# Moving the softmax reciprocal to GpSimd, the high half of the probabilities to ScalarE, and half of the ternary comparisons to GpSimd, in a four-layer attention kernel

## The chip, the cores and the metric

The kernel runs on one core of one Trainium2 chip. The metric is the time of one execution on the device, in microseconds (us).

## The reference

The model has four layers. Each adds a cross attention and then a feed-forward part to the running activations, which are 2 batches of 256 tokens with 512 features:

```python
x = x + tanh(g_xattn[l]) * xattn_l(layernorm(x), ctx)
x = x + tanh(g_ffn[l])   * ffn_l(layernorm(x))
```

Layers 0, 2 and 3 have a softmax attention. Layer 0 has 32 query heads and 8 groups of keys and values, head width 128, 512 keys, and rotary positions. Layer 3 has the same heads, RMS norms on queries and keys, and 768 keys (the context and the tokens). Layer 2 is a low-rank attention of 16 heads of width 32 over 512 keys. All of them compute

```python
probs = softmax(scores)          # exp(scores - max) / sum
out   = probs @ values
```

Layer 2's feed-forward part uses ternary weights, which need two comparisons of each weight:

```python
wq = clip(round(w / scale), -1, 1) * scale    # w > scale/2 minus w < -scale/2
```

## The kernel before

The kernel is one hand-ordered program: each engine has its own list of instructions, and semaphores join the lists. Sums of products that need more than 16-bit accuracy are built from two halves: a tensor is split into a high half (rounded to f16) and a low half (what is left, also f16), and each product is three matmuls (high by high, high by low, low by high; lines 632 to 634).

The three softmax attentions are called A0 (layer 0), A2 (layer 2) and A3 (layer 3). Each is a run of **bodies**: 8 for A0 and A3 (one for each group of keys), 4 for A2. A body is a run of **slots**. In A0 and A3 it has 20: 16 tiles of scores (128 queries of one head by 512 or 768 keys) and four **units**, each of which projects queries for the next body. A2 has 16 slots, all tiles. Every engine goes through the slots in order, and work for tile k is spread over the slots after it:

- TensorE (PE): scores of the slot's tile (L632 to L634); a unit in its place. Of earlier groups of four tiles: three steps of probabilities by values (L834), then in a fourth slot the output projection, "Y" (L849, which waits for the high half of the attention output), and in a fifth its low part (L855). In A0 and A3 the steps that close a group fall so that the output's high half is made in slots 0, 5, 10 and 15, and Y runs in slots 1, 6, 11 and 16.
- VectorE (DVE): the row maximum of the tile (L1667 in A0, L1670 in A2 and A3); the reciprocal of the row sum of the tile one slot back (L1679); the low half of the probabilities of the tile two slots back (L1686), which needs the high half. In A2 the low half is taken after the transposition instead (L1695).
- ScalarE (ACT): the exponential with the row sum (L1212, and the read of its accumulator), which waits for the row maximum; in A3 it also waits for the low half of two tiles before, as A3 has only two buffers of probabilities. After it in the slot: the high half of the attention output (L1220), and in slots 0 to 3 and 10 to 13 the high half of loaded weights (L1175, L1182). Ahead of it in the slot: the high half of a finished unit (L1199). A unit's slot has the squares for the RMS norm (L1105) in A3.
- GpSimd (POOL): for the tile one slot back a tiny addition of 128x1 (L1435, no result of it is used) and the high half of the probabilities, `prob * inv` to f16 (L1440; in A2 `prob * inv` in place, L1437); the work of a unit ahead of it (L1412 in A0; L1366 and the power L1368 in A3); after it the low halves of loaded weights (L1362).
- SyncE (SP): the transposition of the probabilities by DMA once the low half is there, and the loads of weights.

DVE, ACT, POOL and PE run the bodies by `repeat`: the first and the last are written out, those between are a loop with a register. The ternary comparisons of the up weights are on DVE: 16 "above" in A2's first body (L1619), 16 "below" in its last (L1623), each of 128x512. Between A0, A2 and A3 lie other stages that the change does not touch.

## Time and profile before

| what | value |
|---|---|
| time, median of 3 runs | 1614.68 us (1607.44 to 1614.70) |
| the profiled execution: time, span of its core | 1605.23 us, 1603.4 us |
| PE, DVE, ACT, POOL busy | 84%, 69%, 43%, 46% of the span |
| A0's attention (first to last exponential) | 157.9 to 530.4 us |
| A2's attention | 685.7 to about 805 us |
| A3's attention | 1035 to 1535 us |

Busy shares are means over stages with different limits. The two large attentions repeat a body of 47.8 us (A0) and of about 61.2 us (A3), so a fraction of a microsecond in a slot is paid seven or eight times.

### The profile page before, as it was taken

The numbers are of one execution on the slowest core, as the hardware profiler recorded it, in microseconds if no ns is written. First come the engines' busy times: TensorE is split into PE (matmuls) and PEld (weight loads), VectorE is DVE, ScalarE is ACT, GpSimd is POOL, SyncE is SP. The second block draws the span as 40 slices with busy tenths as digits, with TensorE's granted clock in tenths as the row PEclk, the third lists the DMA queues.
The fourth block names the chain that finished last, engine by engine and source line by source line (L and its number), as shares of the span: only waits on it lengthen the run. The fifth ranks groups of instructions, "written<-read, shape, count | busy, mean of one in ns | idle before, by whom it ended". The sixth has DMA issues, their size and how long they took to land.

```text
span 1603.4 us, 24244 instructions
## 1 busy us (share of the span) xinstructions
PE 1345.0 (84%) x7178; PEld 685.5 (43%) x7178; DVE 1104.5 (69%) x2138; ACT 692.0 (43%) x1695; POOL 729.8 (46%) x967
## 2 busy tenths in 40 slices
PE   4988899889998656677788989879988989889868
PEld 2444344444443324345555445434444444444344
DVE  4444887887888686788987433377777777777645
ACT  3222444454443232556665444354444444444321
POOL 2322776776774330034414322266556566556400
PEclk9989999999999866789989999989999999999979
DMA  6000666656655604100012000067766766766630
GB/s 248 26 30 0 139 116 143 139 114 137 143 112 106 145 10 160 51 1 1 1 47 86 26 27 0 1 125 141 145 128 129 152 130 129 155 130 132 126 69 27
DMA packets 380014, 149.31 MB, mean 93 GB/s; under 512 B 352121, under 2 KB 353785, under 8 KB 379442
## 3 DMA queue, kind: packets, MB, share of 16 engines
q1 hardware_dynamic: 378466, 147.96, 41.6%
q10 hardware_dynamic: 1488, 0.59, 0.1%
q8 instruction: 32, 0.52, 0.1%
q14 instruction: 28, 0.23, 0.0%
HBM read 63.58 MB, written 1.05 MB: 40 GB/s over the span
## 4 chain that ended last, share of the span: by engine, by line
PE 53%; DVE 21%; issue 12%; ACT 7%; POOL 5%; DMA 1%; ACTq 0%; DVEq 0%; POOLq 0%
PE PS L632 11%; PE PS L634 11%; PE PS L633 11%; PE PS L834 6%; PE PS L849 6%; DVE arena L1686 4%; DVE arena L1670 3%; PE PS L649 2%; PE PS L855 2%; POOL arena L1440 2%; POOL arena L1362 2%; PE PS L680 1%; ACT arena L1212 1%; DVE arena L1695 1%; ACT arena L1220 1%
## 5 line engine op out<-in xcount | busy, mean ns | idle before, releaser
L632 PE MATMUL PS<-arena 128*128 128x512 f16 (+6 forms) x1164 | 433.5, 374 | 65.6 <-DVE arena L1826 15.4
L633 PE MATMUL PS<-arena 128*128 128x512 f16 (+6 forms) x1164 | 432.1, 373 | 0.0
L634 PE MATMUL PS<-arena 128*128 128x512 f16 (+6 forms) x1164 | 431.2, 372 | 0.0
L1686 DVE SCALAR_TENSOR_TENSOR arena<-arena 128x512 f16<-128x512 f32 (+1 forms) x256 | 277.3, 1083 | 22.1 <-POOL arena L1440 20.4
L1435 POOL TENSOR_TENSOR arena<-arena 128x1 f32<-128x1 f32 x320 | 136.6, 427 | 289.6 <-DVE arena L1679 288.0
L1212 ACT ACTIVATE arena<-PS,arena 128x768 f32<-128x768 f32 (+1 forms) x192 | 159.2, 829 | 249.2 <-DVE arena L1670 131.5
L834 PE MATMUL PS<-arena 128*128 128x512 f16 x960 | 238.8, 381 | 5.9 <-DMA arena<-arena 5.6
L1362 POOL TENSOR_TENSOR arena<-arena 128x512 f16<-128x512 f32 (+2 forms) x144 | 184.3, 1291 | 77.3 <-ACT arena L1120 41.9
L632 PEld LDWEIGHTS PS<-arena 128*128 128x128 f16 (+3 forms) x1164 | 116.5, 100 | 212.5 <-issue 56.5
L1440 POOL TENSOR_SCALAR arena<-arena 128x512 f16<-128x512 f32 (+1 forms) x256 | 207.2, 809 | 0.1
L1670 DVE TENSOR_REDUCE arena<-PS 128x1 f32<-128x768 f32 (+1 forms) x192 | 165.3, 861 | 60.3 <-PE PS L634 59.7
L849 PE MATMUL PS<-arena 128*128 (+1 forms) x512 | 123.1, 384 | 62.4 <-ACT arena L1220 41.0
L1212 ACT ACTIVATE arena<-arena 128x512 f32<-128x512 f32 x128 | 92.2, 720 | 186.8 <-DVE arena L1667 186.1
L634 PEld LDWEIGHTS PS<-arena 128*128 128x128 f16 (+3 forms) x1164 | 116.6, 100 | 127.5 <-issue 14.1
L633 PEld LDWEIGHTS PS<-arena 128*128 128x128 f16 (+3 forms) x1164 | 116.4, 100 | 121.0 <-issue 9.9
L834 PEld LDWEIGHTS PS<-arena 128*128 (+1 forms) x960 | 94.0, 98 | 99.7 <-issue 13.1
L849 PEld LDWEIGHTS PS<-arena 128*128 128x128 f16 x512 | 47.0, 98 | 128.4 <-issue 45.3
L1105 ACT ACTIVATE arena<-PS 128x128 f32<-128x128 f32 x224 | 58.7, 278 | 76.5 <-PE PS L634 67.2
L1551 DVE TENSOR_TENSOR arena<-PS,arena 128x512 f32<-128x512 f32 x56 | 38.4, 686 | 76.6 <-POOL arena L1368 76.6
L1667 DVE CUSTOM_DVE_ANT_0 arena<-PS,arena 128x512 f32<-128x512 f32 x128 | 87.5, 683 | 4.3 <-issue 4.0
L1366 POOL TENSOR_TENSOR arena<-arena 128x4 f32<-128x4 f32 x56 | 11.4, 204 | 168.3 <-ACT arena L1105 168.3
L1412 POOL TENSOR_TENSOR arena<-arena 128x512 f32<-128x512 f32 x32 | 54.1, 1692 | 64.6 <-DVE arena L1546 64.6
(200 smaller groups left out, 1842.6 us busy)
## 6 DMA issues: line engine op xcount, KB each, us to landing
arena<-x_wq SPq DMA_DIRECT2D x16, 1024.0 KB, 6.0
arena<-x_wo SPq DMA_DIRECT2D x16, 1024.0 KB, 6.0
arena<-ctx SPq DMA_DIRECT2D x2, 2048.0 KB, 10.1
arena<-x_wk SPq DMA_DIRECT2D x2, 2048.0 KB, 12.2
arena<-x_wv SPq DMA_DIRECT2D x2, 2048.0 KB, 17.0
arena<-arena SPq DMA_TRANSPOSE x256, 3.7
arena<-f_up SPq DMA_DIRECT2D x1, 4096.0 KB, 14.1
arena<-f_down SPq DMA_DIRECT2D x1, 4096.0 KB, 24.4
```

What stands on the lines that cost most here:

```text
L632: pe.matmul(ps, lh, rh, start=first, stop=False)
L633: pe.matmul(ps, lh, rl, start=False, stop=False)
L634: return pe.matmul(ps, ll, rh, start=False, stop=last)
L834: last = pe.matmul(PS[:, BANK_O, :], m.V[step == 2][:, tile_of(b, c), bass.ds(j * P, P)], PT[step == 3][:, c, :], start=step == 1 and c == ...
L849: pe.matmul(PS[:, BANK_Y, :], m.O[0][:, h, :], m.wo[x][:, par + h, :], start=h + x == 0, stop=False)
L1212: act.activation(dst, src, ACT.Exp, bias=peak[:, k % 4:k % 4 + 1], scale=scale, accum_out=total[:, k % 4:k % 4 + 1]).then_inc(s.exped, 1)
L1362: return pool.tensor_tensor(dst, src, hi, ALU.subtract)
L1435: pool.tensor_tensor(tinyp[:, col], inv[:, col], inv[:, col], ALU.add)
L1440: pool.tensor_scalar(m.split[:, h, 0, :], s.prob[:, prob_ring(a, k), :], inv[:, k % 4:k % 4 + 1], 1.0, ALU.mult, ALU.mult).then_inc(s.prob ...
L1667: dve.tensor_tensor_reduce(s.prob[:, k % 4, :], PS[:, bank, :], negmask[:, k // HG, :], 1.0, BIG, ALU.add, ALU.min, peak[:, k % 4:k % 4 + ...
L1670: dve.tensor_reduce(peak[:, k % 4:k % 4 + 1], PSflat[:, bank * 512:bank * 512 + a.keys], AX.X, ALU.max, negate=True).then_inc(s.peaked, 1)
L1686: dve.scalar_tensor_tensor(out=m.split[:, k % 4, 1, :], in0=s.prob[:, prob_ring(a, k), :], scalar=inv[:, k % 4:k % 4 + 1], in1=m.split[:, ...
```

## The change

- The reciprocal of the row sum leaves DVE. GpSimd computes it as a power, `total ** -1`, on 128x1, straight after the exponential, in all three attentions; the tiny addition goes. A constant of minus one is set at the start.
- In A0 and A3 the high half of the probabilities leaves GpSimd and becomes an `Identity` activation on ACT with the reciprocal as its scale. It stands in the slot after the tile's own, behind a finished unit's high half and ahead of the slot's exponential or squares.
- In A2 the scaling stays on GpSimd and waits for the power.
- The 32 comparisons of the up weights leave DVE and go to GpSimd, one in every second slot over all four bodies of A2.
- GpSimd does a tile's power ahead of a unit's work, where it had the unit first; its bodies are written out instead of looped.

```diff
-        tinyp = R.take("tinyp", [P, 4], F32)
+        minus_one = R.take("minus_one", [P, 4], F32)
...
+def unrolled(a, slot):
+    for i in range(a.bodies):
+        for s in range(a.n):
+            slot(i, s, i == 0, a.n > 16 and i < a.bodies - 1, False)
+    for s in range(a.closed[3] + 6 - a.n):
+        slot(a.bodies, s, False, False, True)
...
 (act_attention, after the finished unit and ahead of the exponential)
+                prev = None if (first and n == 0) or (tail and n >= 1) else a.back(i, n - 1, units, tail)
+                if prev and prev[1] == "tile" and a is not A2:
+                    j, _, k = prev
+                    g, h = divmod(k, HG)
+                    if not (isinstance(j, int) and j == 0 and g == 0):
+                        act.wait_ge(landed[h], 16 * (landed_before[a] + 4 * j + g))
+                    act.wait_ge(s.summed, 16 * j + k + 1)
+                    act.activation(m.split[:, h, 0, :], s.prob[:, prob_ring(a, k), :], ACT.Identity,
+                                   scale=inv[:, k % 4:k % 4 + 1]).then_inc(s.probs_hi, 1)
...
+        def pool_compare(pool, n, step):
+            if step == 0:
+                pool.tensor_scalar(upQ[:, n, :], up[:, n, :], tern[:, 0, 2:3], 1.0, ALU.is_gt, ALU.mult)\
+                    .then_inc(f2_up, 1)
+            else:
+                pool.wait_ge(f2_up, 2 * n + 1)
+                pool.tensor_scalar(below_up[n], up[:, n, :], tern[:, 0, 3:4], 1.0, ALU.is_lt, ALU.mult)\
+                    .then_inc(f2_up, 1)
...
 (pool_attention)
-                item = None if tail else a.back(i, n, units, tail)
-                if item and item[1] == "unit":
-                    pool_unit(pool, a, m, NT * (i + 1) + item[2], item[2] % 2)
...
-                        pool.wait_ge(s.summed, 16 * j + k + 1)
-                        if a is not A2 and not (isinstance(j, int) and j == 0 and g == 0):
-                            pool.wait_ge(landed[h], 16 * (landed_before[a] + 4 * j + g))
-                        pool.tensor_tensor(tinyp[:, col], inv[:, col], inv[:, col], ALU.add)
+                        pool.wait_ge(s.exped, count)
+                        pool.tensor_tensor(inv[:, col], total[:, col], minus_one[:, col], ALU.pow).then_inc(s.summed, 1)
                         if a is A2:
+                            pool.wait_ge(s.summed, count)
...
-                        else:
-                            pool.tensor_scalar(m.split[:, h, 0, :], s.prob[:, prob_ring(a, k), :], inv[:, k % 4:k % 4 + 1],
-                                               1.0, ALU.mult, ALU.mult).then_inc(s.probs_hi, 1)
+                item = None if tail else a.back(i, n, units, tail)
+                if item and item[1] == "unit":
+                    pool_unit(pool, a, m, NT * (i + 1) + item[2], item[2] % 2)
+                if a is A2 and not tail and n % 2:
+                    if i + n == 1:
+                        pool.wait_ge(f2_limit, 1)
+                    pool_compare(pool, 4 * i + n // 4, n // 2 % 2)
...
-            repeat(pool, a, slot)
+            unrolled(a, slot)
...
 (dve_attention)
-                if a is A2:
-                    if first:
-                        if n == 0:
-                            dve.wait_ge(f2_limit, 1)
-                        dve_above(dve, 0, upQ[:, n, :], up[:, n, :], f2_up)
-                    elif isinstance(i, int) and not tail:
-                        dve.wait_ge(f2_up, FF // P + n)
-                        dve_below(dve, 0, below_up[n], up[:, n, :], f2_up)
...
-                        dve.wait_ge(s.exped, 16 * j + k + 1)
-                        dve.reciprocal(inv[:, k % 4:k % 4 + 1], total[:, k % 4:k % 4 + 1]).then_inc(s.summed, 1)
```

## Rows read from the trace of the kernel before

**Rows 1.** The page's busy times over the span.

```profile
PE 1345.0 (84%) x7178; PEld 685.5 (43%) x7178; DVE 1104.5 (69%) x2138; ACT 692.0 (43%) x1695; POOL 729.8 (46%) x967
```

**Rows 2.** Windows (length; PE, PEld, DVE, ACT, POOL; clock): six bodies of A0, 6.25 of A3, A2's third and last.

```profile
205.30:492.00 286.70, 263.23 (x1248) 122.85 (x1248) 235.33 (x624) 129.11 (x287) 199.57 (x264) 1.00 0.62 128
1088.70:1471.40 382.70, 345.15 (x1751) 169.08 (x1751) 281.25 (x400) 180.17 (x505) 227.69 (x299) 1.00 0.67 136
744.80:773.70 28.90, 23.16 (x257) 16.75 (x258) 24.74 (x58) 20.85 (x51) 14.13 (x33) 1.00 0.00 0
773.70:805.00 31.30, 22.86 (x227) 15.11 (x223) 30.57 (x72) 19.22 (x47) 12.86 (x31) 0.95 0.00 1
```

**Rows 3.** Waits of PE, A0's window 205.3 to 492 (total us, times, longest).

```profile
PE PS L849 <- ACT arena L1220: 11.5, 6, 1.9
PE PS L849 <- ACT arena L1175: 10.8, 6, 1.9
```

**Rows 4.** Waits of PE, A3's window 1088 to 1471.

```profile
PE PS L849 <- ACT arena L1220: 13.6, 6, 2.3
PE PS L632 <- DVE arena L1551: 10.3, 19, 0.8
PE PS L849 <- ACT arena L1182: 8.2, 6, 1.4
```

**Rows 5.** Groups by line and shape, whole span: the softmax's instructions.

```profile
L1686 DVE SCALAR_TENSOR_TENSOR arena<-arena 128x768 f16<-128x768 f32 x128 | 154.0, 1203 | 4.1 <-POOL arena L1440 3.8
L1435 POOL TENSOR_TENSOR arena<-arena 128x1 f32<-128x1 f32 x320 | 136.6, 427 | 289.6 <-DVE arena L1679 288.0 <-DMA arena<-arena 0.7
L1686 DVE SCALAR_TENSOR_TENSOR arena<-arena 128x512 f16<-128x512 f32 x128 | 123.3, 964 | 18.0 <-POOL arena L1440 16.6
L1212 ACT ACTIVATE arena<-PS,arena 128x768 f32<-128x768 f32 x128 | 115.3, 901 | 220.9 <-DVE arena L1686 117.5 <-DVE arena L1670 103.3
L1212 ACT ACTIVATE arena<-arena 128x512 f32<-128x512 f32 x128 | 92.2, 720 | 186.8 <-DVE arena L1667 186.1
L1679 DVE RECIPROCAL arena<-arena 128x1 f32<-128x1 f32 x320 | 49.3, 154 | 26.9 <-ACT arena L1212 26.9
```

**Rows 6.** The same view: powers and additions of 128x4, A2's scaling, the comparisons.

```profile
L1368 POOL TENSOR_TENSOR arena<-arena 128x4 f32<-128x4 f32 x56 | 56.6, 1011 | 4.4
L1366 POOL TENSOR_TENSOR arena<-arena 128x4 f32<-128x4 f32 x56 | 11.4, 204 | 168.3 <-ACT arena L1105 168.3
L1437 POOL TENSOR_SCALAR arena<-arena 128x512 f32<-128x512 f32 x64 | 44.2, 691 | 0.0
L1619 DVE TENSOR_SCALAR arena<-arena 128x512 f16<-128x512 f32 x16 | 9.2, 577 | 0.0
```

**Rows 7.** Timeline, A0, slots 9 to 11, ACT and PE (start us, us).

```profile
274.17 0.72 ACT L1212 ACTIVATE arena<-arena 128x512 f32<-128x512 f32 x1 [1.26 <-DVE arena L1667]
274.89 0.71 ACT L1212 ACTIVATE arena<-arena 128x512 f32<-128x512 f32 x1
275.60 0.57 ACT L1220 ACTIVATE arena<-PS 128x512 f16<-128x512 f32 x1
276.93 0.81 PE L849 MATMUL PS<-arena 128*128 x3
```

**Rows 8.** Timeline, A0, slots 4 and 5: DVE and POOL side by side.

```profile
262.86 1.15 POOL L1362 TENSOR_TENSOR arena<-arena 128x512 f16<-128x512 f32 x1
262.92 1.63 DVE L1686 SCALAR_TENSOR_TENSOR arena<-arena 128x512 f16<-128x512 f32 x1
265.77 0.72 DVE L1686 SCALAR_TENSOR_TENSOR arena<-arena 128x512 f16<-128x512 f32 x1
265.93 0.62 POOL L1435 TENSOR_TENSOR arena<-arena 128x1 f32<-128x1 f32 x1 [0.67 <-DVE arena L1679]
```

**Rows 9.** Timeline: A0's first body, PE; A0's last tile, DVE.

```profile
168.50 0.58 PE L632 MATMUL PS<-arena 128*128 128x512 f16 x1 [7.03 <-POOL arena L1362]
...
532.54 0.75 DVE L1686 SCALAR_TENSOR_TENSOR arena<-arena 128x512 f16<-128x512 f32 x1 [0.59 <-POOL arena L1440]
```

More of the change, by code:

```diff
@@ L1449, in slot @@
                         par = (i + 1) % 2 * HG + n - 11
-                        if not isinstance(i, int):
-                            par = pool.snap(par)
                         pool_split(pool, m.wo[1][:, par, :], m.stage[:, n - 11, :], m.wo[0][:, par, :])\
                             .then_inc(m.s.cv_lo, 1)
-            repeat(pool, a, slot)
+            unrolled(a, slot)
         @block.gpsimd
@@ L1675, in slot @@
                     prev = a.back(i, n - 1, units, tail)
-                    if prev and prev[1] == "tile":
-                        j, _, k = prev
-                        dve.wait_ge(s.exped, 16 * j + k + 1)
-                        dve.reciprocal(inv[:, k % 4:k % 4 + 1], total[:, k % 4:k % 4 + 1]).then_inc(s.summed, 1)
-                    elif prev and a is A3:
+                    if prev and prev[1] == "unit" and a is A3:
                         dve_unit(dve, a, m, NT * (prev[0] + 1) + prev[2], prev[2], scores_bank(a, n - 1))
```

10 lines of the change are left out of this document (6 added, 4 removed).

## The prediction

> **What bounds the kernel now.** I read the page's busy times first [rows 1]: TensorE (PE) is busy for 84% of the span, DVE for 69%, ACT for 43%. That alone invites the change, since it takes work from DVE and gives it to the two idler engines. The reader is to see in the windows that it is not so simple [rows 2]. In six steady bodies of A0 PE is busy for 263.2 of 286.7 us at full clock, so it idles 23.5 us, or 3.9 a body of 47.8. In 6.25 bodies of A3 it is 345.2 of 382.7, or 6.0 a body. PE bounds both, and nothing can give back more than these gaps, some 75 us over both attentions. In A2 it is DVE that fills the window of a body with comparisons (30.6 of 31.3 us) and less that of one without (24.7 of 28.9).
>
> The waits then say who makes the gaps. In A0 the output projection Y (L849) waits 22.3 us in twelve waits, that is twice a body, all for ACT [rows 3]. In A3 Y waits 21.8 us for ACT and the scores wait 10.3 us, in 19 waits, for the scaled heads of a unit (L1551) [rows 4]. So it is not DVE's load but ACT's timing that holds PE: Y needs the output's high half (L1220), which stands in ACT's order behind that slot's exponential. ACT's exponentials sit idle for 220.9 us in A3 and 186.8 in A0, waiting for DVE's maximum or low half [rows 5]. The question for the change is whether a slot's exponential and what follows it on ACT come earlier or later.
>
> **The price of the power.** The trace has no 128x1 power. A 128x4 one takes 1.011 us and a 128x4 addition 0.204 [rows 6]: 0.807 for four columns, 0.20 for each if they are done one by one. A 128x1 power is then 0.20 + 0.20 = 0.40. The bounds are 0.20 (an addition's) and 1.01 (the power as measured). I take 0.40, since the rest of the 1.01 is far too long for an instruction's start.
>
> The Trainium skill (GPSIMD Engine Reference, section 7, performance pitfalls for Q7 kernels) says that a chain of dependent fp32 steps costs 4 cycles a step and is hidden by four or more independent ones. By that rule the four columns may have been four interleaved chains, and one column would cost the same 1.01. That is a rival below.
>
> **The price of the high half on ACT.** The nearest rows are the exponentials: 0.72 for 512 columns from SBUF with a per-row operand, 0.90 for 768 [rows 5]. The next instruction of ACT can start a little before the end, so it takes 0.65 and 0.81 of ACT's time. That is 16 x 0.65 = 10 us a body in A0 and 13 in A3, where ACT is idle for over 26 (129.1 busy of 286.7, and 180.2 of 382.7 [rows 2]). The bounds are 0.57 (a plain copy of 512 [rows 7]) and 0.90. The load fits. The order is what costs.
>
> **A0's bodies.** Before, an exponential could follow the last at once: in slots 9 and 10 they start at 274.17 and 274.89, L1220 at 275.60, and Y at 276.93, without a wait [rows 7]. After, three things stand between two exponentials: the sum of the first (about 0.8 after its start), the power on GpSimd (0.40 with the hand-over), and the high half on ACT (0.65). The least distance is 1.85, not 0.72. The second exponential starts at 276.0, L1220 at 276.75, Y at 277.35: 0.4 late. There is a further 0.6 if DVE's low half, whose start is freed by the same maximum, gets in front of the power. [Rows 8] show that these two can't run together: L1686 takes 0.72 when alone and 1.63 beside a split of GpSimd that began 0.06 earlier, and a 128x1 addition takes 0.62 when it comes just after an L1686 began. So 0.4 to 1.0, and I take 0.7. In slots 5 and 15 the same order applies, with exponentials less close: 0 to 0.8 each, taken as 0.4. Slot 0 follows a unit and loses nothing. That is 1.5 a body, and 10.5 us over the seven bodies with units. The bounds are 0 (a late PE gives DVE and ACT time to catch up) and 2.5 a body. In the last body I add 1, since DVE unpacks weights there beside the powers.
>
> The Trainium skill (SBUF — State Buffer, who interferes with whom) says that GpSimd and DVE share one pair of ports as an exclusive lock, that the first comer holds it for its whole instruction, and that DVE needs it in two-port modes or for two SBUF inputs. By that rule each power that meets a low half waits it out, which the 1.63 and 0.62 agree with, and the same rule leaves A2's remaining DVE work, which reads PSUM, free of GpSimd's comparisons.
>
> **A3's bodies.** The distance here is 1.0 + 0.4 + 0.8 = 2.2 against a slot of 61.2 / 20 = 3.06, so the chain alone fits. Two things don't. First, in slot 16 the high half stands between a finished unit's high half and the squares of the next unit, so the squares come 0.8 later. After them come GpSimd's addition and power, L1551, and the scores that already wait for L1551. Some of the 0.8 is covered, because L1551 also stands behind a maximum on DVE. For the three units that can be so hit I take 0.5 a body (0 to 2.4). Second, in slots 1 to 4 and 11 to 15 GpSimd also splits weights (1.15 each [rows 8]), and DVE's low half takes 1.0. A power behind either is up to 1 late, and hi, exponential, L1220 and Y with it. Against it, the low half is no longer blocked by GpSimd's own high half: its mean is 1.203 now [rows 5], and an exponential waits for it 117.5 us in all. I take +0.7 (from -1.0 to +1.3). Together 1.2 a body, 8.4 for seven.
>
> **A2.** Out of DVE go 32 comparisons of 0.58 [rows 6] and the reciprocals of 0.154 [rows 5]. A body with comparisons takes 31.3, one without 28.9 [rows 2]. I take 2.4 for the last body and as much for the first: -5 (0 to -8). GpSimd's load becomes 0.40 + 0.69 + half of 0.69 + hand-overs, or 1.5 a slot, against 28.9 / 16 = 1.81: covered, with 0.3 to spare. If that cover went, GpSimd would bound A2.
>
> **The ends.** In the first body PE waits 7.03 us for the split of the fourth piece of weights [rows 9]. The cycle there was GpSimd's tiny addition, high half and split, about 2.4. It becomes ACT's exponential, conversion and high half, about 1.9. Over three pieces that is 1.5, in A0 and A3: -3 (0 to -4). The last tile of each lost 0.59 waiting for GpSimd's high half [rows 9], which no longer queues: -1.5 for two. The reciprocals of A0 and A3 (0.154 each) free DVE, which idles 18% and 27% of these windows, and reach PE only through the waits counted above. The written-out bodies cost nothing while GpSimd idles half of the time; up to 2 if its instructions come late.
>
> **The sum.** 10.5 + 1 + 8.4 - 5 - 3 - 1.5 = +10.4. The profiled execution takes 1605.2 (its span is 1603.4), so it would become 1615.6. The median of the runs shown is 1614.7, 9.5 above the profiled one, and the difference carried over gives 1625.
>
> **The rivals.**
>
> 1. *ACT has room, and DVE's relief decides* (the other side). For it: each exponential is idle 1.6 us before it ((220.9 + 186.8) / 256), more than power and high half together, and the low half is blocked by about 0.2 in 256 cases. If a quarter of the 3.6 us that Y waits per body went (44.1 over 12.25 bodies), that is -0.9 x 15 = -13.5, and with A2 and the ends -23: 1592. Against it: the mean idle time hides slots like 9 and 10, with none. It decides if the exponentials ahead of L1220 start no later than before.
> 2. *The two cancel.* A0 and A3 lose half of what I take: 1605.2 + 10 - 9.5, so 1615 by the median. It needs that PE's own delay absorbs the rest.
> 3. *The power costs 1.01.* GpSimd's slot in A2 is 2.15, so four bodies take 138 where they took some 120: +18 for -5. In A0 and A3 each of four Ys comes 0.61 later in 16 bodies, +39. In all +72: 1687. It decides from about 0.7 on, where GpSimd's slot in A2 passes 1.81.
>
> **Chances.** The forecast 0.48, rival 1 0.20, rival 2 0.25, rival 3 0.07. Taking 8 us (0.5%) as the bound of what can be told: faster 0.22, the same 0.27, slower 0.51. The bounds of A0, A3 and A2 make the forecast's own range 1608 to 1645. The range for 8 in 10 reaches to 1600 for the near part of rival 1 and to 1648; the far part of rival 1 and rival 3 are outside.
>
> **What would show it.** A 128x1 power near 0.40 in its row; if it is near 1.0, rival 3. In A0 the second of two close exponentials 1.85 or more after the first, and PE's waits for Y above 22.3 us in six bodies; if these waits fall, rival 1. In A3 L1551's waits above 10.3 and the body above 61.2. In A2 bodies near 29 us all through, with GpSimd's comparisons near 0.69. L1686 near 0.72 and 1.0. The prediction is most easily wrong in the order on ACT: how often power and low half meet is a matter of tenths of a microsecond that I have followed in one body of each attention only.

## The result, and the profile after

The changed kernel takes 1673.64 us (1670.07 to 1674.81, four runs), the kernel before 1611.08 (1607.44 to 1614.70) beside it. The ratio is 1.0385, with a 95% interval of 1.0348 to 1.0422: slower by 3.9%. The profiled execution has a span of 1670.9, which is 67.5 more than before. The forecast was 1625 with a range of 1600 to 1648. Its sign was right and its size was not.

First the busy times of the page, which answer [rows 1]:

```profile
PE 1365.6 (82%) x7178; PEld 685.1 (41%) x7178; DVE 1031.3 (62%) x1786; ACT 883.5 (53%) x1951; POOL 654.6 (39%) x744
```

DVE is relieved by 73 us and GpSimd (POOL) by 75, and ACT has 191 more. No engine comes near its limit on the mean, and the kernel is slower. PE is busy 20.6 us more for the same 7178 matmuls and idles 47 us more. So most of the loss lies in waits, and a part in a lower granted clock (0.935 on the mean, for 0.941). Next the windows of the changed kernel: 5.8 steady bodies of A0, A2 as a whole, 6.0 bodies of A3 (columns: window, length, busy time of PE, PEld, DVE, ACT, POOL, granted clock, DMA share, GB/s), which answer [rows 2]; and two windows of A0 at the same place in neighbouring bodies.

```profile
217.50:512.00 294.50, 259.04 (x1206) 120.01 (x1206) 208.98 (x507) 179.62 (x363) 140.94 (x160) 0.98 0.58 121
709.60:853.00 143.40, 98.46 (x897) 59.85 (x895) 90.72 (x153) 80.78 (x189) 135.77 (x154) 0.96 0.00 1
1157.10:1539.60 382.50, 339.12 (x1681) 163.16 (x1682) 245.74 (x289) 254.77 (x575) 159.07 (x193) 0.98 0.64 129
...
217.00:222.00 5.00, 4.53 (x21) 2.07 (x22) 1.98 (x5) 2.68 (x5) 1.10 (x2) 1.00 0.97 238
266.00:271.00 5.00, 3.24 (x9) 1.21 (x10) 2.49 (x6) 3.62 (x8) 1.10 (x2) 0.66 0.88 189
```

The second row is the surprise: in A2 POOL is busy for 135.8 of 143.4 us. It has become the bound there. In A0 and A3 PE idles 35.5 and 43.4 us of the windows, or 6.2 and 7.2 us a body, where it was 3.9 and 6.0 [rows 2]. Its waits say for whom (us in total, times, longest; the rows with most of A0, A3 and A2):

```profile
PE PS L858 <- ACT arena L1238: 29.3, 19, 2.5
...
PE PS L858 <- ACT arena L1238: 14.2, 12, 1.9
PE PS L641 <- DVE arena L1578: 12.4, 18, 0.9
...
PE PS L809 <- POOL arena L1461: 40.7, 30, 2.0
```

L858 is Y and L1238 the copy of the output's high half (L849 and L1220 before). In A0 the copy's share was 11.5 us in six waits [rows 3]; it is 29.3 in nineteen, so three of a body's four Ys now wait for it. In A2 the transposed probabilities wait for GpSimd's scaling (L1461). The prices, from the groups of instructions by shape (count, busy us, mean ns, idle time before them):

```profile
L1458 POOL TENSOR_TENSOR arena<-arena 128x1 f32<-128x1 f32 x320 | 194.1, 607 | 412.5 <-ACT arena L1230 412.5
...
L1443 POOL TENSOR_SCALAR arena<-arena 128x512 f16<-128x512 f32 x16 | 32.1, 2006 | 0.0
...
L1701 DVE SCALAR_TENSOR_TENSOR arena<-arena 128x768 f16<-128x768 f32 x128 | 132.8, 1043 | 3.6 <-ACT arena L1217 3.4
L1217 ACT ACTIVATE arena<-arena 128x768 f16<-128x768 f32 x128 | 119.7, 935 | 82.8 <-POOL arena L1458 82.4
L1701 DVE SCALAR_TENSOR_TENSOR arena<-arena 128x512 f16<-128x512 f32 x128 | 108.9, 850 | 11.4 <-ACT arena L1217 11.4
L1217 ACT ACTIVATE arena<-arena 128x512 f16<-128x512 f32 x128 | 92.1, 719 | 60.5 <-POOL arena L1458 59.1
```

A comparison on GpSimd takes 2.006 us, where the prediction had 0.69 (the scaling's price), and a 128x1 power 0.55 at the median and 0.607 on the mean, where it had 0.40. The low half (L1701) is faster than before, 1.043 and 0.850 for 1.203 and 0.964 [rows 5], because GpSimd's high half no longer blocks it: in experiment 5, which moves the high half alone, the low half takes 1.025 and 0.865, and in 6, which leaves it on GpSimd, 1.275 and 0.977. The timeline of the slots of [rows 7], a body of A0 whose clock stays up (start, us, engine, line):

```profile
277.10 0.72 ACT L1230 ACTIVATE arena<-arena 128x512 f32<-128x512 f32 x1 [5.76 <-DVE arena L1686]
277.99 0.55 POOL L1458 TENSOR_TENSOR arena<-arena 128x1 f32<-128x1 f32 x1 [1.08 <-ACT arena L1230]
278.10 1.03 PE L843 MATMUL PS<-arena 128*128 128x512 f16 x4
278.63 0.72 ACT L1217 ACTIVATE arena<-arena 128x512 f16<-128x512 f32 x1 [0.72 <-POOL arena L1458]
279.26 0.71 ACT L1230 ACTIVATE arena<-arena 128x512 f32<-128x512 f32 x1
...
280.78 0.72 ACT L1217 ACTIVATE arena<-arena 128x512 f16<-128x512 f32 x1 [0.72 <-POOL arena L1458]
281.41 0.71 ACT L1230 ACTIVATE arena<-arena 128x512 f32<-128x512 f32 x1
282.11 0.57 ACT L1238 ACTIVATE arena<-PS 128x512 f16<-128x512 f32 x1
...
283.11 1.25 PE L858 MATMUL PS<-arena 128*128 x5 [0.96 <-ACT arena L1238]
```

The chain is as predicted, exponential, power, high half, exponential, but its length is 2.15 us and not 1.85. The first row of PE holds a second thing: the last values that the copy L1238 needs are complete at 279.13 (278.10 + 1.03). The copy starts at 282.11, three microseconds later, only because three instructions of ACT stand ahead of it.

To see where the 67.5 us lie I take, for every kernel, the first and the last start on the line of the row maximum in each attention (in A0 the last instruction of that line reads the maximum out, 0.6 us after its start). The rest of the span is what lies between and at the ends. The stages are those of the profiled execution. (The numbers are those of the experiments; 9 measures prices. Each ratio is to runs of the kernel before on the same chip as the experiment, where it took 1606 to 1607 us. A3's exponentials run from 1045.5 to 1518.5 us in the kernel before, not from 1035 to 1535 as the table of that kernel has it.)

| kernel | A0 | A2 | A3 | time, us | ratio to before, 95% |
|---|---|---|---|---|---|
| before | 372.5 | 118.4 | 472.2 | 1611.1 | 1 |
| the change | 395.9 | 139.4 | 492.2 | 1673.6 | 1.0348 to 1.0422 |
| 1 comparisons back on DVE | 396.2 | 108.1 | 489.9 | 1634.4 | 1.0162 to 1.0213 |
| 2 before, comparisons moved | 371.7 | 111.4 | 472.3 | 1603.4 | 0.9973 to 0.9993 |
| 3 GpSimd's loops back | 395.9 | 139.4 | 493.1 | 1673.9 | 1.0396 to 1.0461 |
| 4 high half after exponential | 388.7 | 139.7 | 504.0 | 1680.0 | 1.0441 to 1.0476 |
| 5 before, high half on ACT | 406.0 | 117.4 | 465.0 | 1634.1 | 1.0134 to 1.0184 |
| 6 before, powers | 375.3 | 107.9 | 499.5 | 1621.3 | 1.0052 to 1.0101 |
| 7 multiply for power | 376.7 | 117.9 | 476.7 | 1615.6 | 1.0024 to 1.0055 |
| 8 multiply for comparison | 395.9 | 106.0 | 489.0 | 1631.5 | 1.0110 to 1.0172 |
| 10 before, powers in A2 | 369.8 | 109.6 | 472.3 | 1594.7 | 0.9914 to 0.9961 |
| 11 and high half of A3 on ACT | 370.0 | 108.0 | 468.7 | 1583.7 | 0.9836 to 0.9870 |
| 12 and the copy first | 350.8 | 111.7 | 442.3 | 1547.0 | 0.9606 to 0.9643 |
| 13 as 1, copy first | 348.3 | 108.1 | 469.1 | 1566.4 | 0.9737 to 0.9770 |
| 14 before, copy first | 354.5 | 117.9 | 444.7 | 1559.6 | 0.9683 to 0.9730 |
| 15 as 10, copy first | 351.8 | 111.9 | 442.3 | 1548.8 | 0.9631 to 0.9663 |
| 16 as 13, A3's reciprocals on DVE | 348.3 | 109.9 | 445.2 | 1548.7 | 0.9606 to 0.9648 |
| 17 as 16, squares first | 348.7 | 108.1 | 438.3 | 1535.2 | 0.9534 to 0.9567 |
| 18 as 13, squares first | 348.2 | 107.9 | 449.4 | 1549.3 | 0.9629 to 0.9661 |

The change's 67.5 us are thus 23.4 in A0, 21.0 in A2, 5.7 between A2's last maximum and A3's first, 20.0 in A3, +0.4 between A0 and A2, and -3.1 after A3's last maximum. That last stretch varies from 82 to 89 us among the kernels, those with A0 to A3 alike too, so I read nothing from 3 us there.

### The profile page after: what moved, and what is told of

Same layout as the page of the kernel before. It is cut to its first block, busy times and chain, and to the rows that moved or that the text cites. A ratio compares the mean times of both kernels' runs of the same rounds, so it can differ in the third digit from the quotient of the medians.

```text
span 1670.9 us, 23466 instructions
## 1 busy us (share of the span) xinstructions
PE 1365.6 (82%) x7178; PEld 685.1 (41%) x7178; DVE 1031.3 (62%) x1786; ACT 883.5 (53%) x1951; POOL 654.6 (39%) x744
## 4 chain that ended last, share of the span: by engine, by line
PE 38%; POOL 19%; ACT 15%; DVE 14%; issue 12%; DMA 1%; ACTq 1%; DVEq 0%; POOLq 0%
PE PS L641 8%; PE PS L642 8%; PE PS L643 8%; ACT arena L1230 7%; POOL arena L1458 6%; PE PS L858 6%; POOL arena L1380 4%; PE PS L843 3%; POOL arena L1461 3%; DVE arena L1701 2%; POOL arena L1443 2%; POOL arena L1439 2%; ACT arena L1238 2%; DVE arena L1689 2%; PE PS L658 2%
## 5 line engine op out<-in xcount | busy, mean ns | idle before, releaser
L1458 POOL TENSOR_TENSOR arena<-arena 128x1 f32<-128x1 f32 x320 | 194.1, 607 | 412.5 <-ACT arena L1230 412.5
L1217 ACT ACTIVATE arena<-arena 128x512 f16<-128x512 f32 (+1 forms) x256 | 211.8, 827 | 143.4 <-POOL arena L1458 141.5
L1701 DVE SCALAR_TENSOR_TENSOR arena<-arena 128x512 f16<-128x512 f32 (+1 forms) x256 | 241.7, 947 | 15.0 <-ACT arena L1217 14.8
L1380 POOL TENSOR_TENSOR arena<-arena 128x512 f16<-128x512 f32 (+1 forms) x144 | 188.4, 1319 | 84.8 <-ACT arena L1129 41.9
L858 PE MATMUL PS<-arena 128*128 (+1 forms) x512 | 135.2, 412 | 86.2 <-ACT arena L1238 66.2
L858 PEld LDWEIGHTS PS<-arena 128*128 128x128 f16 x512 | 49.4, 103 | 159.8 <-issue 63.7
L1718 DVE TENSOR_TENSOR arena<-PS,arena 128x512 f16<-128x512 f32 x64 | 44.1, 689 | 103.1 <-ACT arena L1238 103.1
L1151 ACT ACTIVATE arena<-PS 128x512 f32 x40 | 23.9, 597 | 116.6 <-PE PS L643 116.6
```

Of the source, the lines that this page charges most:

```text
L858: pe.matmul(PS[:, BANK_Y, :], m.O[0][:, h, :], m.wo[x][:, par + h, :], start=h + x == 0, stop=False)
L1217: act.activation(m.split[:, h, 0, :], s.prob[:, prob_ring(a, k), :], ACT.Identity, scale=inv[:, k % 4:k % 4 + 1]).then_inc(s.probs_hi, 1)
L1380: return pool.tensor_tensor(dst, src, hi, ALU.subtract)
L1458: pool.tensor_tensor(inv[:, col], total[:, col], minus_one[:, col], ALU.pow).then_inc(s.summed, 1)
L1701: dve.scalar_tensor_tensor(out=m.split[:, k % 4, 1, :], in0=s.prob[:, prob_ring(a, k), :], scalar=inv[:, k % 4:k % 4 + 1], in1=m.split[:, ...
```

## The experiments

**1. Comparisons back on DVE.** The changed kernel, and in it:

```diff
-                if a is A2 and not tail and n % 2:
-                    pool_compare(pool, 4 * i + n // 4, n // 2 % 2)
...
+                if a is A2 and first: dve_above(...)   # and dve_below in the last body, as before
```

> The changed kernel with the 32 comparisons of A2 back on DVE where they were; GpSimd keeps power and scaling there (0.55 + 0.69 a slot, below the 1.81 of a slot). The prediction called A2 a gain of 5 us with a comparison at 0.69. Theory: the comparison's 2.006 us on GpSimd made A2 GpSimd-bound, 0.55 + 0.69 + 1.0 = 2.2 a slot; without it A2 goes back from 139.5 to about 119 us between its first and last maximum, the 7 us before A3 shrink to some 2, and the kernel takes 1673.6 - 26 = 1648 (1642 to 1654). Rival: the power ahead of the scaling, or the written-out code, is what made A2 slow; then A2 keeps more than 130 and the kernel stays above 1662.

Measured 1634.35: 39 us back, more than the 26 expected and outside the range. A2 falls to 108.1, ten below the kernel before. The gap from A2 to A3 is the one of before again (239.8; 246.1 in the change, 240.4 before). A0 and A3 keep their 24 and 18. So the comparisons' place is 31 us of A2 and 6 behind it, and the powers by themselves are a gain in A2.

**2. Only the comparisons moved.** The kernel before with the lines above the other way round, and GpSimd's code for A2 written out.

> The kernel before with nothing but the 32 comparisons moved to GpSimd, at the places that the change gives them. GpSimd's slot in A2 is then an addition (0.2 at most), a scaling (0.69) and half of a comparison. If a comparison takes 2.0 wherever it stands, that is 1.9 to 2.0 a slot against the 1.81 of before: 64 slots take 122 to 130, so +4 to +12, and some 5 at the end of A2 (the last comparison and what waits for it): 1611 + 9 to 17 = 1620 to 1628. If 2.0 is due only to the power before it, it takes 0.69 here, A2 gains the 5 us of the prediction, and the kernel takes 1606.

Measured 1603.38, 0.1 to 0.3% faster than before. Both theories missed: a comparison takes 2.00 here too, and yet A2 is 7 us shorter (half of this reaches the median). GpSimd's timeline explains both kernels. First this one, two slots of A2:

```profile
720.52 2.00 POOL L1430 TENSOR_SCALAR arena<-arena 128x512 f16<-128x512 f32 x1
722.48 0.19 POOL L1454 TENSOR_TENSOR arena<-arena 128x1 f32<-128x1 f32 x1
722.65 0.69 POOL L1456 TENSOR_SCALAR arena<-arena 128x512 f32<-128x512 f32 x1
...
724.14 2.00 POOL L1434 TENSOR_SCALAR arena<-arena 128x512 f16<-128x512 f32 x1
```

Then the same stretch of the changed kernel:

```profile
760.60 0.56 POOL L1458 TENSOR_TENSOR arena<-arena 128x1 f32<-128x1 f32 x1
761.26 0.69 POOL L1461 TENSOR_SCALAR arena<-arena 128x512 f32<-128x512 f32 x1
...
763.23 2.00 POOL L1443 TENSOR_SCALAR arena<-arena 128x512 f16<-128x512 f32 x1
765.20 0.57 POOL L1458 TENSOR_TENSOR arena<-arena 128x1 f32<-128x1 f32 x1
```

In both GpSimd runs without a gap. Two slots take 3.62 (720.52 to 724.14) with the addition and 4.60 (760.60 to 765.20) with the power and the hand-over of 0.1 behind it. Eight such pairs are 29.0 and 36.8, which are the middle bodies of A2 in the two traces (29.0 and 36.8). The limit to beat was 28.9 a body. The comparison alone just fits; with the power it doesn't. This is a case of two moves that each shorten A2 alone (by 7.0, and by 10.5 in experiment 6) and lengthen it by 21 together.

**3. GpSimd's code as a loop again in A0 and A3.**

```diff
-            unrolled(a, slot)
+            (unrolled if a is A2 else lambda a, f: repeat(pool, a, f))(a, slot)
```

> The changed kernel with GpSimd's code for A0 and A3 as a loop again (A2 stays written out); same work in the same order. Theory (the chain exponential, power, high half on ACT makes Y late): no change, 1673.6 within 0.3% (1669 to 1679), cycle of two close exponentials 2.15 again. Rival: late instructions of the written-out bodies are part of the power's 0.55 to 1.3 and of the +40 us in A0 and A3; then 5 to 20 us faster and the power's mean below 0.607.

Measured 1673.92, with the power's mean at 0.606. The written-out bodies of A0 and A3 cost nothing; those of A2 stayed as they were.

**4. The high half after the exponential.** On ACT, in each slot of A0 and A3 of the changed kernel:

```diff
-                (high half of tile n - 1)
                 act.activation(dst, src, ACT.Exp, ...)      # or the squares of a unit
+                (high half of tile n - 1)
                 act.activation(m.O[0], ..., ACT.Copy)       # the output's high half
```

> The changed kernel with one edit on ACT: in each slot of A0 and A3 the high half of the tile before stands after the slot's exponential (or squares), not ahead of it. The exponential then waits only for its maximum. Theory (the distance of 2.15 between close exponentials, 0.8 + 0.6 + 0.72, is what makes Y late): the distance falls to some 1.5 (0.72 + 0.72), the power lies beside the next exponential, and of the 24 us in A0 and 16 in A3 two thirds come back: 1673.6 - 27 = 1647 (1640 to 1655). Rival a: it is ACT's load of a high half, not its wait, that delays Y; then A0 and A3 keep theirs and the time stays at 1668 or above. Rival b: the low half, which waits for the high half, comes later and holds the scores' transfers up; slower than 1674.

Measured 1680.03: not faster but slower. A0 gives back 7 and A3 loses 12. The exponential no longer waits for the power, but the longest wait of Y rises from 2.5 to 3.2 us. ACT's timeline at that place:

```profile
264.62 0.72 ACT L1221 ACTIVATE arena<-arena 128x512 f32<-128x512 f32 x1 [0.34 <-DVE arena L1686]
...
265.34 0.71 ACT L1233 ACTIVATE arena<-arena 128x512 f16<-128x512 f32 x1
265.96 0.57 ACT L1238 ACTIVATE arena<-PS 128x512 f16<-128x512 f32 x1
```

The exponential goes as soon as DVE's maximum is there, and the high half now stands between it and the copy. My theory looked at the exponentials; what PE waits for is the copy at the end of the slot, and that has the same work ahead of it. In A3 the weights' conversions, behind it in the slot, are late too: over six bodies Y waits 33.8 us for ACT there, for 23.8 in the changed kernel.

**5. Only the high half moved.** Kernel before; reciprocals on DVE, comparisons on DVE:

```diff
+ (act_attention, ahead of the exponential) the high half as in the change
- (pool_attention) the tiny addition and the high half in A0 and A3
```

> The kernel before with only the high halves of A0 and A3 moved to ACT; reciprocals stay on DVE, the comparisons too, A2 is untouched. The exponential of a slot still waits for the reciprocal (0.154) and the high half before it. Theory L (what delays Y is ACT's own work between close exponentials: a high half of 0.72 or 0.935 each, with the output's copy queued behind them): A0 grows by 14 to 22 and A3 by 12 to 20 as in the changed kernel, 1607 + 34 = 1641 (1633 to 1649). Theory P (the power on the chain is what costs): most is missing here, A0 and A3 together grow by less than 15, 1607 to 1622.

Measured 1634.07, inside theory L's range, but by luck: A0 loses 33.5 us, 10 more than the whole change and 11.5 more than the theory's bound, and A3 gains 7.2 where it was to lose. The timeline of A0 shows why the reciprocal on DVE is no shorter link than the power there:

```profile
279.99 0.72 ACT L1221 ACTIVATE arena<-arena 128x512 f32<-128x512 f32 x1 [1.15 <-DVE arena L1670]
280.55 0.68 DVE L1670 CUSTOM_DVE_ANT_0 arena<-PS,arena 128x512 f32<-128x512 f32 x1
...
281.16 0.16 DVE L1682 RECIPROCAL arena<-arena 128x1 f32<-128x1 f32 x1
...
281.41 0.72 ACT L1208 ACTIVATE arena<-arena 128x512 f16<-128x512 f32 x1 [0.60 <-DVE arena L1682]
...
282.04 0.71 ACT L1221 ACTIVATE arena<-arena 128x512 f32<-128x512 f32 x1
```

The reciprocal (0.16) stands behind the next tile's maximum (L1670, until 281.2), so the distance between exponentials is 2.05. In slots where DVE has more to do it is longer than with the power: 2.56 and 2.62 in the slots from 260.96 us, ahead of the Y that waits longest, where the changed kernel has 2.42 and 2.15. Y waits up to 3.6 us, and PE's clock falls in every body (below). In A3 the slots are longer, and there the high half on ACT is a gain of 7. DVE's low half takes 1.025 us for 1.203 there, as GpSimd's high half no longer blocks it; that this is where the 7 us come from is not shown.

**6. Only the powers moved.** Kernel before; high halves stay on GpSimd, its code is written out:

```diff
-                        pool.tensor_tensor(tinyp[:, col], inv[:, col], inv[:, col], ALU.add)
+                        pool.tensor_tensor(inv[:, col], total[:, col], minus_one[:, col], ALU.pow).then_inc(s.summed, 1)
+                        pool.wait_ge(s.summed, 16 * j + k + 1)
...
-                        dve.reciprocal(inv[:, k % 4:k % 4 + 1], total[:, k % 4:k % 4 + 1]).then_inc(s.summed, 1)
```

> The kernel before with only the reciprocals moved to GpSimd as powers (in all three attentions, in place of the tiny additions, GpSimd's code written out); high halves stay on GpSimd, comparisons on DVE. A2 as in the changed kernel with its comparisons back on DVE: 108 from first to last maximum, 10 less than before. In A0 and A3 the power's 0.55 replaces 0.154 on DVE, a hand-over and an addition of 0.2: theory L expects each within 6 us of before, 1607 - 10 + 4 = 1601 (1596 to 1607). Theory P: A0 and A3 grow by 15 or more, 1612 to 1625.

Measured 1621.33. A2 falls to 107.9 as expected and A0 grows by 2.8, but A3 grows by 27.3: theory L in A0, theory P in A3. There GpSimd has power, high half (0.97) and splits one behind the other, and Y waits 19.4 us for the copy in a window of 370. (A unit's work still stands ahead of the power in this kernel, which the change turns round.)

**7. A multiply in place of the power.** The changed kernel with `ALU.pow` made `ALU.mult`:

> The changed kernel with each 128x1 power on GpSimd replaced by a 128x1 multiply (the probabilities are then not normalised: this leaves out the reciprocal). Some 0.35 leaves the chain between two exponentials (2.15 to 1.8) and GpSimd's slot in A2 (2.3 to 1.95). Theory L: A0 and A3 give back a small part, 4 to 12 together; A2 gives back 64 x 0.3 = 19 or a little less, so 1673.6 - 25 = 1648 (1640 to 1656). Theory P: A0 and A3 give back 20 or more, below 1640.

Measured 1615.60: 58 us back, far more than expected. The 128x1 operation now takes 0.246 on the mean (0.189 at the median). 0.36 us of power were worth 19.2 us in A0, 21.5 in A2 and 15.5 in A3. With a link this short the change costs 4.2 in A0 and 4.5 in A3, and nothing in A2.

**8. A multiply in place of the comparison.** The changed kernel with `ALU.is_gt` and `ALU.is_lt` made `ALU.mult`:

> The changed kernel with the operation of the 32 GpSimd comparisons replaced by a multiply of the same operands, shapes and types (the ternary up weights are then wrong: this leaves out the comparison). If the comparison itself is dear, the multiply takes 0.69 to 0.81, GpSimd's slot in A2 is 0.55 + 0.69 + 0.4 = 1.65, A2 takes 106 to 112 and the kernel 1673.6 - 35 = 1639 (1632 to 1646). If the operands or the place make the 2.0, it stays 2.0 and the time 1674.

Measured 1631.49 and A2 at 106.0: it is the operation that costs 2.0 us, not its operands or its place.

**9. The prices by themselves.** The kernel before, with probes on GpSimd ahead of its work.

```diff
+                for wd in (1, 2, 4, 8, 16):
+                    probing(pool.tensor_tensor(probe_d[:, 0:wd], onesm[:, 0:wd], probe_m[:, 0:wd], ALU.pow))
...
+                for op in (ALU.is_gt, ALU.is_lt, ALU.mult):
+                    probing(pool.tensor_scalar(probe_h, onesm, probe_m[:, 0:1], 1.0, op, ALU.mult))
+                    probing(pool.tensor_scalar(probe_h[:, 0:32], onesm[:, 0:32], probe_m[:, 0:1], 1.0, op, ALU.mult))
```

> The kernel before with a row of probes on GpSimd ahead of its work, while the other engines wait for data: powers of 128x1, 2, 4, 8 and 16, additions of 1, 4 and 16, and tensor-scalar comparisons and multiplies of 128x128 and 128x32 to f16. The prediction's price model (a base of 0.20 as for an addition, 0.20 for each column) gives powers of 0.40, 0.60, 1.01, 1.8 and 3.4. What the 0.55 of the changed kernel points to is a larger base and a smaller step: (1.011 - 0.55) / 3 = 0.154 a column, so 0.55, 0.70, 1.01, 1.63, 2.86; interleaved chains (the rival) would give 1.01 for 1, 2 and 4. A comparison should be about 2.9 times a multiply at 128 columns as at 512 (2.006 and 0.69) if it costs by the element.

The groups of powers and of the 128x1 addition by shape (mean ns is the second number behind the bar):

```profile
L1476 POOL TENSOR_TENSOR arena<-arena 128x16 f32<-128x16 f32 x2 | 5.8, 2901 | 0.2
...
L1476 POOL TENSOR_TENSOR arena<-arena 128x4 f32<-128x4 f32 x2 | 2.0, 1012 | 0.2
L1476 POOL TENSOR_TENSOR arena<-arena 128x2 f32<-128x2 f32 x2 | 1.4, 709 | 0.2
L1476 POOL TENSOR_TENSOR arena<-arena 128x1 f32<-128x1 f32 x2 | 1.1, 564 | 0.2
L1478 POOL TENSOR_TENSOR arena<-arena 128x1 f32<-128x1 f32 x2 | 0.4, 191 | 0.2
```

And its timeline, a comparison of 128 and 32 columns, then a multiply of 128 and 32:

```profile
9.22 0.73 POOL L1480 TENSOR_SCALAR arena<-arena 128x128 f16<-128x128 f32 x1
10.04 0.40 POOL L1481 TENSOR_SCALAR arena<-arena 128x32 f16<-128x32 f32 x1
...
11.84 0.38 POOL L1480 TENSOR_SCALAR arena<-arena 128x128 f16<-128x128 f32 x1
12.31 0.29 POOL L1481 TENSOR_SCALAR arena<-arena 128x32 f16<-128x32 f32 x1
```

A power costs about 0.41 plus 0.155 a column. The comparison costs (0.73 - 0.40) / 96 = 3.4 ns a column, the multiply 0.9; carried on to 512 columns that is 2.04 for the comparison, which is what it takes. The ratio of the two at 128 columns is 1.9, not 2.9, as both carry a fixed part of some 0.27. (The last probes of the row ran beside DVE's work and took up to 2.17; they are left aside.)

**10 to 12. The parts that gained, kept.** In 10 the powers of A2 alone are on GpSimd; in 11 the high halves of A3 are on ACT as well, with A3's reciprocals on DVE; in 12 the copy comes first on ACT, in A0 and A3:

```diff
+                for j, g, step in a.group_steps(i, n, first, tail):
+                    if step == 3 and m is not None:
+                        act.wait_ge(s.valued, 4 * j + g + 1)
+                        act.activation(m.O[0], heads(PS[:, BANK_O, :]), ACT.Copy).then_inc(s.o_hi, 1)
                 (high half, exponential or squares)
-                (the same four lines)
```

> The kernel before with one part of the change: A2's reciprocals as powers on GpSimd (its code written out there); everything else, A0 and A3 above all, as before. From the runs so far A2 takes 108 instead of 118.4 between its first and last maximum wherever GpSimd has the powers and DVE the comparisons, and A0 and A3 stay at 372.5 and 472.2: 1607 - 10 = 1597 (1594 to 1601). Rival: the 10 us of A2 are given back before A3, 1604 or more.

> As the one before, and the high halves of A3 alone on ACT, with A3's reciprocals on DVE. The run with high halves on ACT in both had A3 at 465.0 instead of 472.2 and lost in A0 alone. So A0 372.5, A2 108, A3 465: 1607 - 10 - 7 = 1590 (1586 to 1594).

> As the one before, and in A0 and A3 the copy of the output's high half on ACT stands first in its slot, ahead of the high half and the exponential. The reading tested is that Y waits for that copy only because of its place in ACT's order (the values are complete about 1.5 us before it starts): Y's waits for the copy, 25.1 us in the two steady windows before, should nearly vanish, of which some 15 reach the end: 1590 - 15 = 1575 (1568 to 1584). Rival: the next releaser (a conversion of weights on ACT, the low half of the output on DVE) is just behind, or the exponential that now stands behind the copy is late for the scores; then 1587 to 1594.

Measured 1594.73, 1583.65 and 1547.02. The first is 0.4 to 0.9% faster than before, against the rival that A2's gain would be given back. Its four runs lie between 1588.5 and 1599.3, so what the second adds is better read from the stages: A3's gain is 3.6 from first to last maximum, half of what was expected, though the kernel's time is below the expected range. The third gains 37 where 15 were expected.

**13 to 15. What the copy's place had to do with the change.** The same edit on the changed kernel with its comparisons on DVE (13), on the kernel before (14), and on kernel 10 (15):

> The changed kernel with its comparisons back on DVE and, in A0 and A3, the copy of the output's high half first in ACT's slot. The chain exponential, power, high half is all there, 2.15 us. Theory Q (power and high half reach PE only through the copy that is queued behind them): A0 falls from 396 to 355 or so and A3 from 490 to 450, and the kernel from 1634 to 1555 (1545 to 1570), within 1% of the version that keeps high halves of A0 on GpSimd. Theory R (the chain itself is too slow for the slots, and the copy is only the first place where that shows): A0 and A3 give back less than half of what they lost, and the kernel stays above 1600.

> The kernel before with only the copy first in ACT's slot. Theory Q: the 25.1 us that Y waited for the copy in two steady windows vanish, and no 1.9 is left in any body; A0 372.5 to 352, A3 472.2 to 450, 1607 - 42 = 1565 (1555 to 1575). If the gain of 37 us in the version run last came from the copy together with A3's high halves on ACT, then here A3 keeps 465 or more and the kernel takes 1585.

> The kernel before with the copy first and A2's powers on GpSimd; high halves of A3 stay on GpSimd. If the parts add up, A2's 9 come off the run with the copy alone: about 1556 (1547 to 1566); the version with A3's high halves on ACT as well (1547) should stay ahead by some 7.

Measured 1566.44, 1559.56 and 1548.79. In A0 theory Q holds: 396.2 falls to 348.3, although the chain of 2.15 us is all there, and with the copy first the change's arrangement of A0 is even 6.2 us better than that of before (354.5). In A3 it holds by a half: 489.9 falls to 469.1, but before falls to 444.7, so 24 us of the change remain there. Kernel 13 lies in its range by two misses of opposite sign (A0 7 us below what was expected, A3 19 above). Kernel 15 is 1.8 behind kernel 12 and not 7, with the same 442.3 in A3: with the copy first, the high halves on ACT gain nothing there. What is left is another wait, PE's for the scaled heads of a unit, in a window of six bodies of kernel 13:

```profile
PE PS L641 <- DVE arena L1574: 26.9, 19, 1.7
```

**16 to 18. The way by which A3 loses.** 16 puts A3's reciprocals back on DVE. 17 and 18 place, in the slots of A3 that hold a unit, the squares ahead of the high half on ACT, in kernel 16 and in kernel 13:

```diff
+                late = (a is A3 and this slot's item is a unit)
-                if prev and prev[1] == "tile" and a is not A2:
+                if prev and prev[1] == "tile" and a is not A2 and not late:
                     (high half)
                 (exponential or squares)
+                if prev and prev[1] == "tile" and a is not A2 and late:
+                    (high half)
```

> The parts that have shown a gain, put together: the changed kernel with comparisons on DVE and the copy first (1566), and A3's reciprocals back on DVE; A0 and A2 keep the powers on GpSimd, A0 and A3 the high halves on ACT. From the stages seen, A0 348, A2 108, A3 442 instead of 469: 1566 - 27 = 1539 (1534 to 1545). If A3's 24 us do not come from its powers but from its high halves beside the early copy, A3 stays above 460 and the kernel above 1555.

> As the one before, and in the slots of A3 that hold a unit the squares stand ahead of the high half on ACT. The scores wait 16 us in 18 or 19 waits for the unit's scaled heads, whose chain begins with the squares. If a high half of 0.94 ahead of the squares is what makes them late, these waits fall by up to 0.9 a unit and the kernel by 5 to 15 us against the one before. If the chain's later members decide (addition and power on GpSimd, the place behind a maximum on DVE), within 3 us.

> The changed kernel with comparisons on DVE and the copy first (1566), and the squares ahead of the high half in A3's unit slots. Theory S (the high half ahead of the squares, 0.9, makes the scaled heads late: 26.9 us of waits in six bodies): A3 falls from 469 by 8 to 20. Theory T (in A3 it is the power that stands behind splits of weights on GpSimd, up to 3 us, as the trace of that kernel shows in the slots after a unit): A3 changes by less than 5, and 1566 stays within 5.

16 has A3 at 445.2, so the powers are the cause there; its time, 1548.71, is 10 above what was expected, in the span as 3 each in A3 and the last stretch, 2 each in A2 and between A0 and A2, and 1 ahead of A0: mostly stages that the edit does not touch, which vary by such amounts. 18 falls by 17 us to 1549.27 and its A3 by 19.7: theory S. The wait for the scaled heads falls from 26.9 to 9.5. But without the powers the same edit is worth 6.9 in A3 (17 against 16). So the 20 us need both: a high half ahead of the squares, and a power ahead of this high half that comes late. Of the 24 us that the powers cost in A3 (13 against 16), 11 stay with the squares first (18 against 17). How late is seen in kernel 13's timeline, in the slot behind a unit:

```profile
1168.37 0.90 ACT L1234 ACTIVATE arena<-PS,arena 128x768 f32<-128x768 f32 x1
1169.16 0.19 ACT L1234 ACTIVATION_READ_ACCUMULATOR arena<-PS,arena 128x1 f32 x1
1169.24 2.98 POOL L1380 TENSOR_TENSOR arena<-arena 128x512 f16<-128x512 f32 x2
...
1172.18 0.54 POOL L1458 TENSOR_TENSOR arena<-arena 128x1 f32<-128x1 f32 x1
...
1172.81 0.94 ACT L1221 ACTIVATE arena<-arena 128x768 f16<-128x768 f32 x1 [2.94 <-POOL arena L1458]
```

The sum is there at 1169.35. GpSimd has two splits of weights in front, one of them slowed by DVE's low half, and the power starts 2.8 us later. ACT idles for 2.94.

Kernel 17 is the best of all, 1535.16 us: 4.3 to 4.7% faster than before. It has A0 as the change has it, A2's powers on GpSimd and its comparisons on DVE, A3's high halves on ACT with reciprocals on DVE, the copy first, and the squares first.

## Why the prediction was wrong, point by point

- **What bounds the kernel.** Right: PE bounds A0 and A3, and its waits are for ACT's timing and, in A3, for the scaled heads, not for DVE's load. DVE lost 73 us of work, and the total rose.
- **The price of the power.** The first term that failed. I took 0.40, from a base of 0.20 like an addition's and 0.20 a column; it is 0.41 and 0.155. The measured 0.55 lay inside the bounds of 0.20 and 1.01. Nothing in the trace supported that base. What the missing 0.15 to 0.2 us cost can be estimated, though no run has a power of 0.40. It lies 43% of the way between the mean prices of experiment 7 and of the change (0.246 and 0.607) and 59% of the way between the medians (0.189 and 0.548). By a straight line A0 would have grown by 12 to 16 us and A3 by 11 to 14, where the prediction had 10 (10.5 + 1, less half of the ends' 3) and 7 (8.4, less the same). The rest, 8 to 11 and 6 to 9 us, is the power's.
- **Rival 3's rule.** By the Trainium skill (GPSIMD Engine Reference, section 7) as I applied it, one column should have cost as much as four. The powers of 0.564, 0.709 and 1.012 for one, two and four columns do not agree with that.
- **The price of the high half on ACT.** Right: 0.719 and 0.935 for predicted rows of 0.72 and 0.90, and the next instruction starts 0.63 after its start (278.63 to 279.26), for 0.65.
- **A0's bodies.** The order of events came as written, with 2.15 for 1.85 between exponentials. A body grew by 3.2 (47.9 to 51.1) and not by 1.5. Of this 2.4 are waits: Y waits 0.96 in slot 11, where I had 0.7; it waits 1.2 and 0.6 more than before in slots 16 and 6, where I had 0.4 each; and nothing more in slot 1, as predicted (0.25 for a transposition went). The other 0.8 is a cost that the prediction did not have, the clock: Y waits 2.5 us once in a body, and in every second body the clock falls there (0.66 over the five microseconds from 266, 1.00 one body earlier), so Y takes 3.4 us for 1.9. The bodies alternate between 50.3 and 51.8.
- **A3's bodies.** 8.4 predicted, 20.0 measured (the prediction's parts for its ends were another -2). One steady body before, then two of the changed kernel (columns as above):

```profile
1162.00:1223.40 61.40, 55.28 (x283) 27.09 (x282) 45.21 (x65) 28.87 (x80) 36.97 (x49) 1.00 0.66 137
...
1217.80:1280.60 62.80, 55.31 (x282) 26.85 (x281) 41.05 (x49) 42.50 (x96) 26.63 (x33) 1.00 0.64 134
1280.60:1345.90 65.30, 58.23 (x282) 27.53 (x281) 40.98 (x49) 42.62 (x96) 26.27 (x33) 0.95 0.62 128
```

Where the clock stays up a body grew by 1.4, and I had 1.2. The parts are near the named ones: the scores wait 2.1 us a body for the scaled heads, for 1.6, and 1.2 for exponentials, for 0.4. What I had left out is the clock: three of six bodies are longer (63.8, 65.3 and 65.4), together by some 6 us. The rest is the first body (+2.8) and the last (+2.4), where I had a gain. That my two ways were priced as if they were apart shows once the copy stands first. There they are in series: the squares wait for the high half, this for the power, and this for up to two splits (2.98 us, where I had taken "up to 1"). The scaled heads' wait is 26.9 us in that kernel (13), for 12.4 in the change as it is, and with the squares ahead of the high half (18) A3 is 20 us shorter.
- **A2.** The term that failed most: -5 predicted, +21.0 in A2 and +5.7 behind it. I costed the comparison on GpSimd by the scaling's 0.69 because the shape was the same, and gave no upper bound, though the trace had no comparison on GpSimd. It costs 2.006, 2.9 times as much. GpSimd's slot is 2.30 against the 1.81 that I had named as the point from which it decides. The comparison on DVE takes 0.58 [rows 6] (0.64 for the 16 "below"), so moving it multiplies its price by 3.2 to 3.5. The Trainium skill (GPSIMD Engine Reference, section 8, key points) says that DVE is about twice as fast for elementwise work; by an estimate from that, 0.58 would have become 1.2 us, short of what the trace shows but well above my 0.69. The relief itself I took too small: with a multiply in the comparison's place (experiment 8) A2 is 12.4 us shorter than before, where I had 5. My 2.4 for a body came from the last two bodies alone; the first, with comparisons, takes 27.8, and the second, without, 31.3 at a clock of 0.89.
- **The ends.** The first body of A0 is shorter by 2.0 in its first half (20.5 to 18.5), near the 1.5, but as a whole it grew (45.5 to 46.2), and so did A3's (56.1 to 58.9). So the gain of 3 did not come. From the first to the last maximum of the last body A0 took 42.6 for 38.8, where I had +1. And 0.59 for each of two last tiles is 1.2, not the 1.5 of the sum.
- **The rivals.** Rival 1 (ACT has room) is refuted by Y's waits; it is true of A3 with reciprocals on DVE (experiment 5, -7.2). Rival 3's consequence, GpSimd as the bound in A2, came true by another price than the one it named.
- **The range.** The bounds covered the power, not the comparison. A comparison at 2.0 is worth 32 us against my sum (21.0 + 5.7 and the 5 that I took off), and 39 by experiment 1, more than the 23 from my forecast to the range's upper end. With the multiply in its place the kernel takes 1631, inside the range, but this would have been luck: A0 and A3 grow by 40 us there, where I had 17, and the forecast was counted from 1614.7, while the kernel before took 1607 beside that run.

What stays open: why the clock falls in every second body of A0 and not in each after the same wait of 2.5 us, and in A3 in three of six bodies after a wait of 1.9, while before it stayed up after 2.3.

## What to carry to other kernels

An operation has a price on an engine, not a shape: before moving one to GpSimd, look for that very operation there, and if the trace has none, bound it from above by several times the cheap one (here 2.9 times). Add up the engine's slot with all moves of the change together, since two that each fit can fail as a pair. And where a wait ends at an instruction, ask when its inputs were complete: in the kernel before, the copy stood up to 1.9 us behind its data in A0 and up to 3.1 in A3, in an in-order queue, and moving four lines gave 47 us, more than anything in the change.

## What the runs showed of the hardware

- GpSimd's comparison (tensor-scalar, f32 to f16) costs 3.4 ns a column, a multiply of the same form 0.9; a power of 128xn costs 0.41 + 0.155 n us.
- A wait of PE can be followed by a second price, the clock. In the steady bodies of the kernel before Y waits up to 2.3 us and always takes 1.9. In the changed kernel, after waits of 2.5 in A0 and 1.9 in A3, it takes 1.9 in some bodies and 3.2 to 3.6 in others, at a granted clock of 0.50 to 0.57, so mostly at the lower level (1.2 GHz, not 2.4). In kernel 5, with waits of 3.6 in six bodies of A0, it takes 3.3 to 3.6 each time. No run separates the wait from what else stands around it.
- A DVE instruction on SBUF and GpSimd's split still slow each other: the two splits of 2.98 us above are 1.16 and 1.86, the second of them beside a low half that takes 1.29.
